# One maximum of scores over two PSUM banks instead of two over one bank each, in alternating banks

### Which function is being tuned?

```python
def L0(q, k):                                    # x, ctx
    score = einsum('bhqd,bhkd->bhqk', split(q @ Wq.T + bq), split(k @ Wk.T + bk)) * scale
    attn = softmax(where(mask, -inf, score))     # its row maximum is what this change touches
    x = q + merge(attn @ split(k @ Wv.T + bv)) @ Wo.T + bo
    return layernorm(x) * gamma + beta

def L1(q, k):
    scores = einsum('bhqd,bhkd->bhqk', Q_, K_) / D_HEAD ** 0.5
    scores = where(causal, scores, -1e9)
    att = layernorm(merge(softmax(scores) @ V_) + q) * ln_g + ln_b
    return gelu(att @ W1.T + b1) @ W2.T + b2 + att
```

### What was edited?

Both halves of a group are written first, and one reduction of 128 x 1024 takes the 16 maxima of the group; the semaphores count groups instead of halves. Even groups go to `psS`, odd groups to `psA`. Group 1 waits until the low parts of the queries have been taken out of `psA`, and group `i` from 2 on waits for the maximum of group `i - 2`.

```diff
+        def max_bank(i):
+            return psS if i % 2 == 0 else psA
...
                 nm = nm0 if l == 0 else nm1
+                if i == 1:
+                    wait(pe, q_lo_ready[l], t.count(KC, KC))
+                elif i > 1:
+                    wait(pe, mx_ready[l], t.count(SUB, i - 1))
                 for c in range(KC):
-                    if i > 0:
-                        wait(pe, mx_ready[l], t.count(SUB * KC, KC * (i - 1) + c + 1))
-                    last = pe.matmul(psS[:, c, :], q_hi[l][:, c, tok], kb_hi[l][:, c, :], start=True, stop=not masked)
+                    last = pe.matmul(max_bank(i)[:, c, :], q_hi[l][:, c, tok], kb_hi[l][:, c, :], start=True, stop=not masked)
                     if masked:
-                        last = pe.matmul(psS[:, c, :], nm[:, tok], tile_id[:], start=False, stop=True)
-                    last.then_inc(sn_ready[l], 1)
+                        last = pe.matmul(max_bank(i)[:, c, :], nm[:, tok], tile_id[:], start=False, stop=True)
+                last.then_inc(sn_ready[l], 1)
 
             def turn_max(l, t, tx, ty):
-                wait(pe, mx_ready[l], t.count(SUB * KC, SUB * KC))
+                wait(pe, mx_ready[l], t.count(SUB, SUB))
...
             def maximum(l, t, i):
-                for c in range(KC):
-                    if t is not None:
-                        wait(dve, sn_ready[l], t.count(SUB * KC, KC * i + c + 1))
-                        dve.tensor_reduce(mx[l][:, i, c * HC:(c + 1) * HC], psS[:, c, :].rearrange("p (h k) -> p h k", k=KEYS),
-                                          AXX, ALU.max).then_inc(mx_ready[l], 1)
+                if t is not None:
+                    wait(dve, sn_ready[l], t.count(SUB, i + 1))
+                    dve.tensor_reduce(mx[l][:, i, :], max_bank(i)[:].rearrange("p c (h k) -> p (c h) k", k=KEYS),
+                                      AXX, ALU.max).then_inc(mx_ready[l], 1)
```

### Where does the old version spend its time?

The page is one execution under the profiler, slowest core; times in us unless marked ns, Lnnn a source line. Parts: engine busy times, 40 slices in busy tenths (PEclk is TensorE's granted clock), DMA queues, the critical chain, the costliest instruction groups (busy, mean ns, idle before and its releaser), DMA issues.

```text
span 541.5 us, 6964 instructions
## 1 busy us (share of the span) xinstructions
PE 493.3 (91%) x2228; PEld 328.8 (61%) x2228; DVE 332.6 (61%) x461; ACT 301.3 (56%) x459; POOL 204.9 (38%) x161
## 2 busy tenths in 40 slices
PE   3889896967999999999999999999999998859997
PEld 2637553623585768665757576666666675525776
DVE  4626866377556876488649774877487747743311
ACT  2146252433786378626872687358835873346680
POOL 6203230241085307640663156513633253004652
PEclk9988877786999999999999999999999999978999
DMA  7681605041131624061507150615041500320011
GB/s 242 145 262 40 156 18 129 6 109 48 45 75 31 163 57 98 1 157 41 119 1 168 43 131 2 143 53 116 2 112 59 117 4 0 89 70 0 1 39 41
DMA packets 36543, 42.43 MB, mean 78 GB/s; under 512 B 15650, under 2 KB 19364, under 8 KB 36516
## 3 DMA queue, kind: packets, MB, share of 16 engines
q1 hardware_dynamic: 35684, 41.30, 30.1%
q10 hardware_dynamic: 832, 0.80, 0.5%
HBM read 11.41 MB, written 5.24 MB: 31 GB/s over the span
## 4 chain that ended last, share of the span: by engine, by line
PE 77%; DVE 8%; ACT 5%; SPq 4%; DMA 3%; issue 2%; POOL 0%; DVEq 0%; ACTq 0%
PE psP L456 9%; PE psP L457 8%; PE psP L458 8%; PE psS L607 7%; PE psS L578 5%; PE psA L463 4%; PE psA L465 4%; PE psA L464 4%; PE psF L711 4%; PE psF L623 3%; PE psS L611 3%; PE psP L623 3%; PE psF L626 3%; PE psP L626 3%; PE psS L580 2%
## 5 line engine op out<-in xcount | busy, mean ns | idle before, releaser
L1427 POOL TENSOR_TENSOR h_lo<-h_f,h_hi 128x512 fp32r<-128x512 f32 x64 | 86.3, 1363 | 174.9 <-ACT h_hi L932 174.7
L951 ACT ACTIVATE probs<-psS 128x512 f32<-128x512 f32 x128 | 70.1, 593 | 48.0 <-PE psS L611 20.3
L1183 DVE TENSOR_REDUCE mx<-psS 128x8 f32<-128x512 f32 x128 | 82.6, 684 | 22.9 <-PE psS L580 11.6
L578 PE MATMUL psS<-kb_hi,q_hi 128*128 128x512 f32 x128 | 57.4, 479 | 8.5 <-DVE mx L1183 7.0
L607 PE MATMUL psS<-qs,ks 128*128 128x512 f32 x128 | 57.5, 470 | 8.3 <-DMA qs<-nmx 4.6
L456 PE MATMUL psP<-n_hi,w_hi 128*128 128x512 f32 x128 | 52.1, 407 | 1.1 <-DVE n_lo L1223 0.6
L926 ACT ACTIVATE h_f<-psP,b1f 128x512 f32<-128x512 f32 x64 | 43.9, 686 | 12.7 <-PE psP L458 8.9
L457 PE MATMUL psP<-n_lo,w_hi 128*128 128x512 f32 x128 | 50.1, 392 | 0.0
L458 PE MATMUL psP<-n_hi,w_lo 128*128 128x512 f32 x128 | 50.0, 390 | 0.0
L607 PEld LDWEIGHTS psS<-qs,ks 128*128 128x128 f32 x128 | 26.2, 206 | 34.1 <-issue 13.6
L456 PE MATMUL psP<-h_hi,w_hi 128*128 128x512 f32 x96 | 41.6, 434 | 0.0
(11 more groups left out here) (152 smaller groups left out, 1035.5 us busy)
## 6 DMA issues: line engine op xcount, KB each, us to landing
qs<-q_hi SPq DMA_DIRECT2D x128, 128.0 KB, 2.3
qs<-q_lo SPq DMA_DIRECT2D x64, 128.0 KB, 2.3
x_raw<-in_xT SPq DMA_DIRECT2D x8, 512.0 KB, 4.1
outT<-res SPq DMA_DIRECT2D x16, 256.0 KB, 2.1
ks<-kt_hi_scratch SPq DMA_DIRECT2D x32, 32.0 KB, 1.9
raw_w<-in_w1T SPq DMA_DIRECT2D x1, 1024.0 KB, 7.4
raw_w<-in_w2T SPq DMA_DIRECT2D x1, 1024.0 KB, 9.8
raw_wq<-in_wqT SPq DMA_DIRECT2D x2, 256.0 KB, 4.8
```

Of the source, the lines that this page charges most:

```text
L578: last = pe.matmul(psS[:, c, :], q_hi[l][:, c, tok], kb_hi[l][:, c, :], start=True, stop=not masked)
L951: act.activation(probs[:, p % NPB, :], psS[:, p % 2, :], ACT.Exp, scale=SCALE).then_inc(pr_ready[l], 1)
L1183: dve.tensor_reduce(mx[l][:, i, c * HC:(c + 1) * HC], psS[:, c, :].rearrange("p (h k) -> p h k", k=KEYS), AXX, ALU.max).then_inc(mx_ready[ ...
L1427: pool.tensor_tensor(h_lo[:, g, :], h_f[:, g % NHF, :], f(h_hi[:, g, :]), ALU.subtract).then_inc(h_lo_ready, 1)
```

### How long did it take before?

| | |
|---|---|
| time, median of 3 runs | 543.67 us (543.02 to 543.82) |
| the profiled execution: its own time, its span | 543.34 us, 541.5 us |
| mean granted TensorE clock | 0.950 of full speed |
| TensorE matmuls (PE) busy | 493.3 us (91%) |
| VectorE (DVE) busy | 332.6 us (61%) |
| ScalarE (ACT) busy | 301.3 us (56%) |
| chain that ended last, by engine | PE 77%, DVE 8%, ACT 5%, queue of SyncE (SPq) 4%, DMA 3% |
| VectorE idle before a maximum | 22.9 us, ended by a matmul into `psS` |

### What was expected?

TensorE was taken to bound the kernel (77% of the chain that ended last). The terms 2.4 + 0.8 - 1.8 - 0.3 sum to +1.1 us; with part of the later tail perhaps absorbed, 544.5 us was forecast, range 541.9 to 546.0 us.

### Faster or slower?

Change in run time: +0.71%.

The changed kernel takes 546.29 us (median of 6 runs, 544.05 to 548.15) against 543.1 us for the kernel before in the same comparison. The ratio is 1.0071, with a 95% interval of 1.0035 to 1.0106: slower by 0.7%, or about 3.9 us (1.9 to 5.8); the two medians differ by 3.2 us. The profiled executions have spans of 546.4 us after and 541.5 us before; the one after was the longest of its six runs, so the traces are compared stage by stage rather than by their spans.

The account below looks back on a forecast made before the run.

Parts of the forecast that it names:

- a gain of 2.1 us at the start of the run: Start of the run: shorter waits for maxima, -1.8 us in the second tile's layer 0, -0.3 us in the first's layer 1.
- the alternate banks buy nothing: Middle steps: matmuls between the groups already cover the maximum, so alternating banks gain nothing there.
- the transposes of layer 0 come 0.40 us later: Last group of a tile, layer 0: TensorE stands still about 0.40 us, in six tiles from the third on, +2.4 us.
- In layer 1 the same costs 0.13 us a tile: Last group, layer 1: feed-forward matmuls end just as the transposes start; +0.13 us in six steps, +0.8 us.
- The two tails: Later end of a tile's last maximum before the transposes: +2.4 us in layer 0, +0.8 us in layer 1.
- Each maximum saves 0.07 us on VectorE: VectorE, each group: one operation over two PSUM banks takes 1.22 us, a pair of maxima 1.29 us.
- Part of the later tail may be absorbed: Middle steps: part of the last groups' delay before the transposes may vanish in later waits; no separate size given.
- The second tile's layer 0 gives back 1.8 us: Second tile, layer 0: 6.73 us from first maximum to work behind the last; back-to-back maxima need 4.9 us; -1.8 us.
- the first tile's layer 1 0.3 us: First tile, layer 1: a gain of some 0.3 us, the rest hidden by the DMA queue.

### Why was the prediction wrong?

The main cause of the 0.7% is the later start of the maximum at both ends of a tile's four groups. It costs 0.71 us in each of the five pipeline steps that run in the regular middle, about 3.6 us of the 3.9 us measured. With every group reduced in halves again and the alternating banks kept, a step fell from 56.90 to 56.19 us, which is the step before the change, and the time to 0.9984 of the kernel before (0.9945 to 1.0024). With only the first and the last group in halves, a step took 56.21 us and the time was 0.9989 (0.9944 to 1.0034). Two steps of the forecast failed: it put nothing for the later start of a tile's first maximum, which costs about 0.2 us a step, and it took a gain of 2.1 us at the start of the run to last to the end, of which the measured time shows nothing.

- *No matmul is added or removed, and in the middle of the run the alternate banks buy nothing, because other matmuls already cover the maximum.* Right: with the banks alternating and the halves kept, the step is 56.19 us as before.
- *The last group's maximum starts when its second half is written, so the transposes of layer 0 come 0.40 us later.* Right: TensorE's wait ahead of them grew from 0.21 to 0.30 us to 0.62 to 0.70 us, by 0.40 or 0.41 us in each of the five steps, and with the last group alone in halves it was 0.21 to 0.29 us again.
- *In layer 1 the same costs 0.13 us a tile.* Right: from the last feed-forward matmul to the transposes it takes 0.35 us instead of 0.23 us in each of six steps. The whole stretch from the transposes of layer 0 to those of layer 1 is only 0.05 to 0.08 us longer, as the attention's matmuls in it gave some of this back. The two tails together, 0.53 us a step, agree with the 0.56 us that came back with the last group alone in halves.
- *Each maximum saves 0.07 us on VectorE.* So it does, but the forecast held the later start against the last group only and put nothing at the first, and this step of it failed. The first group's maximum starts about 0.4 us later too. Behind it in VectorE's order stands the centering of another tile, from which ScalarE and GpSimd make the sum for that tile's variance statistic (a matmul with ones, for the layer norm), and TensorE stops at that statistic. It came 0.18 to 0.22 us later in every middle step; with the first group in halves as well, 0.13 us of a step came back (56.34 to 56.21 us). Without this the forecast's tails are 0.53 us a step, 3.2 us in six; the traces have 0.71 us, 3.6 us in five.
- *Part of the later tail may be absorbed.* In the two traces none was: the changed kernel is 4.5 us behind at the eighth tile's transposes of layer 0, where the regular middle ends (417.34 and 412.80 us), and 4.9 us at the end of the two traces.
- *The second tile's layer 0 gives back 1.8 us and the first tile's layer 1 0.3 us, and both last to the end.* The last part of this failed, and it is the larger share of the miss. The first gain is there: 4.78 us from the first maximum to the work behind the last, where it had been 6.73, and the transposes came 1.9 us earlier behind the statistic ahead of those groups (8.77 us, before 10.70). Part of that goes with the clock: in the trace of before the score matmuls of the third group and of most of the fourth start 0.43 us apart or more, in the changed kernel mostly 0.23 us; whether the alternate banks brought that about is not shown. And the gain did not last. From that statistic to the first score matmul behind the transposes, only 1.1 us of it are left (12.45 us against 13.57 before), because the 16 small bias matmuls in between took 3.2 us instead of 2.4, at a granted clock of 0.50 instead of 0.68. Of the first tile's layer 1 about 0.2 us were left, as TensorE then waited 1.40 us instead of 0.23 for a copy of the maxima by DMA. At the first score matmul of that layer the changed kernel was ahead by 0.4 us (97.29 us and 97.73), and at the end of that attention it was behind by 0.4 us (115.30 and 114.88). The measured 3.9 us leave about +0.3 us for everything outside the middle steps (-1.7 to +2.2 by the ratio's interval), where the forecast had counted 2.1 us of gain and about 0.3 us of absorbed tails.

What took the gain at the start is shown by the clock in this trace, not by an experiment. The same matmuls, from the first score matmul of the first tile's layer 1 to the next step's statistic, took 17.15 us before, 18.01 us in the changed kernel and 15.40 us with the halves kept and the banks alternating; with the last group alone in halves it was 15.39 us, with the first and the last 16.97 us. The view of windows (length, busy us of each engine, granted clock as PEclk, DMA share, GB/s) has for 97 to 113 us before

```profile
97.00:113.00 16.00, 13.91 (x71) 8.46 (x69) 5.42 (x7) 8.77 (x15) 5.96 (x5) 0.86 0.01 1
```

in the changed kernel

```profile
97.00:113.00 16.00, 14.27 (x69) 9.12 (x69) 5.00 (x7) 8.46 (x15) 3.89 (x5) 0.81 0.00 1
```

and with alternating banks and halves

```profile
97.00:113.00 16.00, 11.73 (x70) 7.18 (x70) 7.26 (x10) 8.90 (x15) 6.38 (x6) 0.98 0.03 7
```

The granted clock is a mean of the two levels, 1.2 and 2.4 GHz, at which matmuls of 512 columns start 0.43 or 0.23 us apart here. Over the stretch itself it was 0.89 before, 0.84 in the changed kernel, 0.98 with alternating banks and halves, 0.99 with the last group alone in halves and 0.90 with the first and the last; its length times this clock is 15.1 to 15.3 us in all five, so the differences are the clock's. What set the clock is not shown: just ahead of the stretch TensorE had waited much alike for maxima and for the copy where it came out as 0.84 (1.41 and 1.40 us) and as 0.98 (1.17 and 1.59 us). The Trainium skill, TensorE: Matmul & The Clock Gate, section What's actually happening, says of the number of matmuls at the lower clock that it is "run-variable"; the 25 runs of the kernel before beside the experiments, 535.75 to 543.85 us, are in line with that. Their time follows the clock: the four at a mean clock of 0.965 have spans of 533.9 to 534.8 us, the four at 0.946 of 541.9 to 542.0 us.

The clock does not make the 0.7%, though. At like mean clock the changed kernel is still the longer one (against the same 25 runs): a span of 545.0 us against 541.2 and 541.5 at 0.950, 542.2 against 538.5 and 538.6 at 0.952, 543.7 against 539.4 to 540.2 at 0.953, 543.9 against 538.5 to 539.7 at 0.956. Whether the start gains 2 us, 1 us or nothing in the mean is left open: the intervals of the two kernels that keep the alternating banks without the late starts (-3.0 to +1.3 us and -3.0 to +1.8 us against before) hold all three.

### What carries over to other kernels?

Merging two operations into one moves the start of the first to the readiness of the last. In the middle of a covered sequence that is free; at the last group, on which the next stage waits, and at the first, behind which other work queues on the same engine, it costs part of the time between the two inputs: in layer 0 here 0.41 us and about 0.2 us of 0.47. So one looks for what hangs on each instance: here halves for the first and the last group and whole groups between them kept the step at 56.21 us where whole groups everywhere made it 56.90. And a gain in a start-up stretch where TensorE mostly waits isn't carried to the end by subtraction; the next transfer and the granted clock of the stretches behind it are to be checked first.

### What did the runs show of the hardware that was not expected?

Two maxima of 512 elements back to back cost less than two single ones: each lasts 0.68 us, the pair 1.28 to 1.29 us, so the second starts about 0.61 us after the first. The merged one lasts 1.22 us. The Trainium skill, VectorE: DVE Perf Modes, section on the TRN2 errata, gives 120 cycles plus one per element at 0.96 GHz for VectorE from PSUM to SBUF, which as an estimate makes 0.66 and 1.19 us and a saving of 0.12 us a group. The single durations agree within 0.03 us; the saving here is 0.06 to 0.07 us, because the neighbours overlap.
